# Attention of a differential-attention and mixture-of-experts block, rewritten on 32-row groups of TensorE, with maxima ahead of exponentials in each slot

## The chip, the cores and the metric
The kernel runs on one core of a Trainium2 chip. The metric is the device time of one execution in microseconds (us), the median of several runs. One execution was taken by the profiler; all rows of the trace come from it.

## What is computed
Input x is 32 sequences of 256 tokens with 128 features. Attention has 16 heads of width 8 with two query and key sets, and values of width 16; its output is added to x and normalised. Then a feed-forward stage follows (a shared part and the best 2 of 8 experts, hidden width 512), which this change leaves as it is.

```python
q1, q2, k1, k2 = heads(q1_w), heads(q2_w), heads(k1_w), heads(k2_w)   # 16 heads of 8
v = heads(v_w)                                                        # 16 heads of 16
att1 = softmax(where(causal, q1 @ k1.T / sqrt(8), -inf))
att2 = softmax(where(causal, q2 @ k2.T / sqrt(8), -inf))
lam = exp(sum(lambda_q1 * lambda_k1)) - exp(sum(lambda_q2 * lambda_k2)) + LAMBDA_INIT
y = (att1 - lam * att2) @ v
y = (y - mean(y)) / sqrt(var(y) + EPS) * (1 - LAMBDA_INIT)            # per head
x = layernorm(x + y @ c_w)
x = layernorm(x + ffn(x))
```

## The kernel before
Each engine has its own program, written out by hand and tied to the others by semaphores. A loop runs over the sequences n; each sequence has two octets o = 2n + g of 8 heads, and an octet has 12 items: 4 units u by 3 kinds (two quads and their shared upper part). Two passes over the scores are made. The first (`max_scores`, L618) finds each row's maximum with the queries in front, the second (`exp_scores`, L642), an octet later, makes the transposed scores, from which the exponential is taken. Both have the causal half only: of 256 x 256 scores a block of 128 x 256 and one of 128 x 128.

float32 precision is reached by splitting numbers in a rounded high part and a rest: a weight product is three matmuls (`product3`, L594), and queries and keys are stacked in 32 rows a head, 24 of them being high and low parts of the 8 features, and one more for the row's maximum (`round_proj` L345 on ScalarE, `stack` L450 on VectorE). `project` (L601) makes such a stack for a quad and one of q or k, 8 times a sequence. To use matmuls over all 128 partitions the stacks are spread by DMA to block diagonals with zeros around them (`spread`, L217, on SyncE's queue, four DMAs of 128 KB each time), so that one head is picked out of four.

`maximum` (L494, VectorE) reduces an item from one of three PSUM banks. `shift` (L659) transposes the maxima on TensorE, and `add_shift` (L460) adds them to the query stack. `exponentials` (L369, ScalarE) reads one of two banks of 512 columns into `probs`; `mask` (L280, GpSimd) zeroes what lies above the diagonal; `attend` (L670) sums values with these weights, four heads beside each other on quarter columns of the array; `save_y`, `transpose_y` (L689) and `scale_y` (L465) bring the sums back to tokens in rows and divide. `centre_heads` and `scale_heads` (L294, L303, GpSimd) normalise each head, with a power of -0.5 at L309; then come `transpose_heads`, `project_out` (L711), `residual` and `normalize`.

TensorE's order is in `iteration` (L719): in each of 12 steps one item of maxima of octet o and one of exponentials of octet o - 1, each behind its wait for its bank; then the weighted sums, shift and projections for octet o + 1, then the first four exponentials of octet o. The middle sequences run in a hardware loop (`loop`, L193).

The banks and the order of one step:

```python
    max_bank, exp_bank, t_bank = (banks[0], banks[1], banks[4]), banks[2:4], banks[7]
...
                    for j in range(ITEMS):
                        if cur:
                            max_scores(o, g, j)
                        if old and EARLY + j < ITEMS:
                            exp_scores(o - 1, 1 - g, EARLY + j)
```

## Time and profile before

| | us |
|---|---|
| median of 3 runs | 1928.25 |
| lowest, highest | 1924.20, 1928.58 |
| the profiled execution | 1927.43 |
| its span, first to last instruction | 1925.7 |
| TensorE busy (matmuls) | 1644.6 (85%) |
| TensorE weight loads busy | 1380.2 (72%) |
| VectorE busy | 1372.9 (71%) |
| ScalarE busy | 1096.7 (57%) |
| GpSimd busy | 1057.8 (55%) |
| mean granted TensorE clock | 0.942 |

Attention fills the span up to about 1324 us, the feed-forward stage the rest. Engines: PE is TensorE's matmuls, PEld its weight loads, DVE VectorE, ACT ScalarE, POOL GpSimd, SP SyncE, whose queue (SPq) issues the DMAs. Busy time is that of instructions on an engine; matmuls are pipelined, so that their start-to-start distance tells more than their length. A shape such as 128*32 is partitions by columns of the array that a matmul uses. Behind a row, in brackets, stands the idle time of the engine ahead of it and what ended it.

### The profile page before, as it was taken

To read this page: it belongs to the slowest core of one execution; us is meant where nothing else is said; L and a number is where in the kernel's file an instruction comes from. 1 tells how busy PE (TensorE), PEld (TensorE's weight loads), DVE (VectorE), ACT (ScalarE), POOL (GpSimd) and SP (SyncE) were. 2 spreads that over 40 slices of the span, in tenths; PEclk is the share of its full clock that TensorE was granted. 3 is DMA by queue.
4 is the path that set the end of the run, shared out by engine and by line. 5 is a ranking of instruction groups with operands and counts; after the bars stand their busy time and mean duration, and the time that the engine had idled before them with its cause. 6 is when DMAs were issued, how large, how long until landed. Compare 5 with 4: busy or idle time off the path is not lost. (4 is left out here: it accounts for less than half of the span.)

```text
span 1925.7 us, 44510 instructions
## 1 busy us (share of the span) xinstructions
PE 1644.6 (85%) x14195; PEld 1380.2 (72%) x14195; DVE 1372.9 (71%) x2994; ACT 1096.7 (57%) x1820; POOL 1057.8 (55%) x1400
## 2 busy tenths in 40 slices
PE   4999999999999999999999999983555659999940
PEld 4888888888888888888888888872444547777730
DVE  7777778787878788787878788762444456666655
ACT  1556555565656555565656565552444438888844
POOL 3365546554565546554565556553666644555566
PEclk9999999999999999999999999996788779999975
DMA  2223232222223232322223232324544455666626
GB/s 43 62 52 74 60 74 52 67 66 60 65 52 74 60 74 52 69 64 62 63 52 73 60 74 52 72 47 124 157 126 146 142 183 192 227 228 228 225 95 203
DMA packets 131670, 190.15 MB, mean 99 GB/s; under 512 B 17973, under 2 KB 77287, under 8 KB 125594
## 3 DMA queue, kind: packets, MB, share of 16 engines
q1 hardware_dynamic: 122522, 172.51, 32.8%
q0 software_dynamic: 9088, 16.94, 2.6%
q8 instruction: 26, 0.43, 0.1%
q14 instruction: 34, 0.28, 0.0%
HBM read 86.17 MB, written 37.92 MB: 64 GB/s over the span
## 5 line engine op out<-in xcount | busy, mean ns | idle before, releaser
L288 POOL TENSOR_SCALAR_AFFINE_SELECT probs<-probs 128x256 f32<-128x256 f32 (+1 forms) x768 | 370.0, 500 | 522.6 <-ACT probs L372 515.7
L372 ACT ACTIVATE probs<-bank 128x512 f32<-128x512 f32 x768 | 451.1, 597 | 165.6 <-PE bank L653 160.5
L505 DVE TENSOR_REDUCE maxima<-bank 128x2 f32<-128x512 f32 (+1 forms) x768 | 481.1, 684 | 23.1 <-PE bank L640 17.6
L653 PE MATMUL bank<-q_diag,k_stack 128*128 128x256 f32 (+1 forms) x2048 | 410.3, 307 | 13.3 <-ACT probs L372 12.9
L631 PE MATMUL bank<-k_diag,q_stack 128*128 128x256 f32 (+1 forms) x2048 | 372.7, 291 | 5.5 <-DMA k_diag<-k_stack 3.1
L653 PEld LDWEIGHTS bank<-q_diag,k_stack 128*128 128x128 f32 x2048 | 300.0, 194 | 25.1 <-issue 16.3
L631 PEld LDWEIGHTS bank<-k_diag,q_stack 128*128 128x128 f32 x2048 | 299.0, 192 | 23.2 <-DVE maxima L505 9.1
L1409 DVE TENSOR_TENSOR h_lo<-h,h_hi 128x512 fp32r<-128x512 f32 x220 | 158.5, 721 | 176.2 <-ACT h_hi L1218 176.1
L640 PE MATMUL bank<-causal,ident_bf 128*128 128x256 bf16 (+1 forms) x768 | 246.3, 321 | 0.0
L1140 POOL DMA_INDIRECT y_dram<-y_row,xin x156 | 153.5, 984 | 137.3 <-DVE y_row L1367 95.4
L684 PE MATMUL bank<-probs,v_aug 128*32 128x256 f32 (+1 forms) x4096 | 195.3, 332 | 1.5 <-POOL probs L288 1.5
L349 ACT ACTIVATE rounded<-bank,pat 128x512 fp32r<-128x512 f32 x128 | 99.5, 777 | 152.0 <-PE bank L599 152.0
L597 PE MATMUL bank<-xT_hi,w_lo 128*128 128x256 f32 x512 | 168.9, 330 | 9.6 <-DVE k_stack L456 7.2
L309 POOL TENSOR_TENSOR y_mean<-y_rstd,neg_half 128x32 f32<-128x32 f32 x32 | 174.9, 5466 | 2.7
L357 ACT ACTIVATE y_sb<-bank 128x512 f32<-128x512 f32 x128 | 76.6, 598 | 168.9 <-PE bank L684 168.9
L463 DVE TENSOR_TENSOR q_stack<-bank,q_stack 128x512 fp32r<-128x512 f32 x128 | 82.5, 686 | 125.1 <-PE bank L666 125.1
L1119 POOL DMA_INDIRECT xs_dram<-rec,slot_i x128 | 131.0, 1023 | 67.3 <-issue 39.0
L684 PEld LDWEIGHTS bank<-probs,v_aug 128*32 128x32 f32 x4096 | 115.8, 110 | 66.1 <-issue 12.7
L456 DVE SCALAR_TENSOR_TENSOR q_stack<-bank,pat,rounded 128x512 fp32r<-128x512 f32 x128 | 93.8, 751 | 78.2 <-ACT rounded L352 78.2
L599 PE MATMUL bank<-xT_hi,w_hi 128*128 128x256 f32 x512 | 145.0, 283 | 0.0
L598 PE MATMUL bank<-xT_lo,w_hi 128*128 128x256 f32 x512 | 145.0, 283 | 0.0
L1218 ACT ACTIVATE h_hi<-h 128x512 fp32r<-128x512 f32 x220 | 139.1, 632 | 7.0
(207 smaller groups left out, 3042.4 us busy)
## 6 DMA issues: line engine op xcount, KB each, us to landing
w_block<-w_dram SPq DMA_DIRECT2D x39, 1024.0 KB, 5.0
k_diag<-k_stack SPq DMA_DIRECT2D x256, 128.0 KB, 2.3
q_diag<-q_stack SPq DMA_DIRECT2D x256, 128.0 KB, 2.4
xin<-xs_dram SPq DMA_DIRECT2D x39, 260.0 KB, 4.6
rec<-x_dram SPq DMA_DIRECT2D x16, 512.0 KB, 6.5
w_dram<-fw_stage SPq DMA_DIRECT2D x8, 1024.0 KB, 6.1
w_block<-y_dram SPq DMA_DIRECT2D x16, 512.0 KB, 4.2
x_in<-in_attn_x SPq DMA_DIRECT2D x32, 128.0 KB, 2.2
```

Source lines behind the costliest of these rows:

```text
L288: nc.gpsimd.affine_select(out=v, in_=v, compare_op=ALU.is_ge, fill=0.0, base=0, pattern=[[0, v.shape[1]], [1, P]], channel_multiplier=-1). ...
L309: nc.gpsimd.tensor_tensor(y_mean[:], y_rstd[:], neg_half[:], ALU.pow).then_inc(pool_step, 1)
L372: nc.scalar.activation(probs[g][:, j, :], exp_bank[j % 2][:], ACT.Exp, scale=SCALE).then_inc(exp_done, 1)
L505: nc.vector.reduce_max(dst, src, AX.X).then_inc(max_done, 1)
L597: mm(dst, a_lo, b_hi, start=first, stop=False, skip_group_check=True)
L598: mm(dst, a_hi, b_lo, start=False, stop=False, skip_group_check=True)
L631: mm(bank[:, at:at + w], q_stack[g][:, a, m, qt * P:(qt + 1) * P], k_diag[g][:, a, u, m * T:m * T + w], start=(k == 0), stop=False, skip_g ...
L640: mm(dst, ident_bf[:], mask, start=False, stop=True, skip_group_check=True).then_inc(max_ready, 1)
L653: last = mm(bank[:, at:at + w], k_stack[g][:, a, m, kt * P:(kt + 1) * P], q_diag[g][:, a, u, m * T + q0:m * T + q0 + w], start=(k == 0), s ...
L684: last = mm(y_bank[q][32 * u:32 * u + 32, m * T + q0:m * T + q0 + w], v_aug[:, kt, 4 * quad + u, :], rhs, start=(kt == 0), stop=(kt == 1))
L1140: nc.gpsimd.indirect_dma_start(y_dram[:], bass.IndirectOffsetOnAxis(ap=x[:, k, C:C + 1].bitcast(I32), axis=0), y_row[b % 2][:, k, :], None ...
L1409: nc.vector.tensor_sub(h_lo[c % 4][:], h[c % 4][:], h_hi[c % 4][:]).then_inc(lo_done, 1)
```

## The change
Attention is rewritten; the feed-forward stage has only its banks named in another way.

- Queries and keys get one projection each for the whole sequence (`project(n, j)`). ScalarE takes the high part, VectorE the rest, both go to DRAM (three writes), and four reads bring them back as stacks of 24 rows a head at partitions 32u. No block diagonals: a score matmul uses the 24 rows of its head (25 with the maximum's row), that is, one 32-row group of the array.
- A sequence has 12 slots of two items. Slot s of pass i makes maxima of sequence i and exponentials of sequence i - 1. The two items of a slot lie in neighbouring row groups and their matmuls alternate between them. TensorE first waits for the maxima's banks, makes the maxima's matmuls and their causal masks, then waits for the exponential of the slot before and makes the exponentials' matmuls.
- The exponentials have one pair of banks, read by one instruction of 1024 columns; GpSimd's masks are 12 a sequence.
- The maxima of an octet are transposed by two matmuls to 16 rows, saved by ScalarE and sent to the query stack by DMA.
- The two softmax results are combined before division (`combine`), values are centred through their weights, so that the mean of a head needs no pass, and the variance is scaled to match.
- The loops are written out in Python: no hardware loop.

```diff
+        pairs = [ctx.enter_context(nc.psum_tensor(f"pair{i}", [P, 2, 512], F32)) for i in range(4)]
+        banks = [pairs[i // 2][:, i % 2, :] for i in range(8)]
...
+    max_bank, exp_pair = (banks[0][:, 0, :], banks[0][:, 1, :], banks[1][:, 0, :]), banks[2]
+    y_bank, m_bank, n_bank = banks[3][:, 0, :], banks[3][:, 1, :], banks[1][:, 1, :]
...
+            def spread(n, j):
+                part = parts_dram[n % 2, j]
+                for r in range(3):
+                    sp.wait_ge(*((part_done, 2 * n + j + 1) if r == (1, 2)[j] else (part_hi_done, 2 * n + j + 1)))
+                    sp.dma_start(part[r], (part_lo if r == (1, 2)[j] else part_hi)[j][:].bitcast(F32)
+                                 ).then_inc(parts_out[j], 16)
+                sp.wait_ge(parts_out[j], 48 * (n + 1))
+                wait(sp, exp_ready, 2 * SLOTS * (n - 2))
+                rows = part.rearrange("r (u d g) x -> u r d g x", u=UNITS, g=QUADS)
                 for u in range(UNITS):
...
+                    sp.dma_start((q_stack, k_stack)[j][n % 3][32 * u:32 * u + ROWS].bitcast(F32), rows[u]
+                                 ).then_inc(stack_in[n % 3], 16)
+            def send_shift(n, o):
+                sp.wait_ge(shift_saved, 2 * n + o + 1)
+                sp.dma_start(q_stack[n % 3][ROWS:P:32, 2 * o:2 * o + 2, :].bitcast(F32), shift_rows[o][:].bitcast(F32)
+                             ).then_inc(shift_in[o], 16)
...
+                for s in range(SLOTS):
+                    if s == 9 and live(i + 3):
+                        sp.wait_ge(xT_ready, i + 2)
+                        sp.dma_start(x_in[(i + 3) % 2][:], x_t[i + 3]).then_inc(x_in_loaded[(i + 3) % 2], 16)
+                    if s == 1 and live(i - 3):
+                        wait(sp, z_done, i - 3)
+                        sp.dma_start(x_res[:], x_t[i - 3]).then_inc(x_res_loaded, 16)
+                    if s == 2 and live(i - 1):
+                        send_shift(i - 1, 1)
+                    if s == 6 and live(i + 1):
+                        spread(i + 1, 0)
+                    if s == 8 and live(i):
+                        send_shift(i, 0)
+                    if s == 8 and live(i + 1):
+                        spread(i + 1, 1)
...
+            def exponential(n, s):
+                act.wait_ge(exp_ready, 2 * (SLOTS * n + s + 1))
+                wait(act, y_ready, QUADS * n + (2 * (s // 6) - 2))
+                nc.scalar.activation(probs[s // 6][:, s % 6].rearrange("p b q -> p (b q)"),
+                                     exp_pair[:].rearrange("p b q -> p (b q)"), ACT.Exp, scale=SCALE
+                                     ).then_inc(exp_done, 1)
...
+            def combine(n, g):
+                c = QUADS * n + g
+                dve.wait_ge(yt_ready, c + 1)
+                v = m_bank.rearrange("p (m t u c) -> p m t u c", m=2, t=NQT, c=32)
+                own = slice(4 * g, 4 * g + 4)
+                if g == 0:
+                    wait(dve, heads_done, n - 1)
+                nc.vector.reciprocal(ratio_den[:], v[:, 1, :, :, DV]).then_inc(combine_step, 1)
+                dve.wait_ge(combine_step, 4 * c + 1)
+                nc.vector.tensor_mul(ratio[:], v[:, 0, :, :, DV], ratio_den[:]).then_inc(combine_step, 1)
+                nc.vector.tensor_copy(den_eps[n % 2][:, :, own], v[:, 0, :, :, DV])
+                dve.wait_ge(combine_step, 4 * c + 2)
+                nc.vector.tensor_mul(ratio[:], ratio[:], neg_lam[:, own].unsqueeze(1).broadcast_to([P, NQT, UNITS])
+                                     ).then_inc(combine_step, 1)
+                dve.wait_ge(combine_step, 4 * c + 3)
+                nc.vector.tensor_mul(y_two[:], v[:, 1, :, :, 0:DV],
+                                     ratio[:].unsqueeze(3).broadcast_to([P, NQT, UNITS, DV])).then_inc(combine_step, 1)
+                dve.wait_ge(combine_step, 4 * c + 4)
+                nc.vector.tensor_add(y_one[n % 2][:, :, own, :], v[:, 0, :, :, 0:DV], y_two[:]).then_inc(combined, 1)
...
+            def scores(n, s):
+                o, j = s // 6, s % 6
+                parts = []
+                if live(n):
+                    for b in range(2):
+                        for a in range(2 if j < 4 else 4):
+                            parts.append((a, 2 * b, "max", b, 2 * (j % 2) + b))
+                if live(n - 1):
+                    for b in range(2):
+                        for a in range(4 if j in (2, 3) else 2):
+                            parts.append((a, 2 * b + 1, "exp", b, 2 - 2 * (j % 2) + b))
+                c = 2 * (SLOTS * n + s)
+                if live(n):
+                    if s == 0:
+                        pe.wait_ge(stack_in[n % 3], 16 * 8 * (n // 3 + 1))
+                    wait(pe, max_done, c - 1)
+                for a, _, kind, b, u in sorted(parts):
+                    if kind == "max":
+                        r = slice(32 * u, 32 * u + ROWS)
+                        q, k = q_stack[n % 3], k_stack[n % 3]
+                        g, m, w = (2 * o + j // 2, a, T) if j < 4 else (2 * o + a // 2, a % 2, P)
+                        at = m * T + (P if j < 4 else 0)
+                        mm(max_bank[(c + b) % 3][:, a * w:(a + 1) * w], q[r, g, at:at + P], k[r, g, m * T:m * T + w],
+                           start=(a == 0), stop=False, skip_group_check=True)
+                if live(n):
+                    for b in range(2):
+                        if j < 4:
+                            dst = max_bank[(c + b) % 3].rearrange("p (m k) -> p m k", k=T)[:, :, P:T]
+                        else:
+                            dst = max_bank[(c + b) % 3].rearrange("p (a k) -> p a k", k=P)
+                        mm(dst, ident_bf[:], causal[:].unsqueeze(1).broadcast_to([P, dst.shape[1], P]),
+                           start=False, stop=True, skip_group_check=True).then_inc(max_ready, 1)
+                if live(n - 1):
+                    if j == 0:
+                        pe.wait_ge(shift_in[o], 16 * n)
+                    wait(pe, exp_done, SLOTS * (n - 1) + s)
+                for a, _, kind, b, u in sorted(parts):
+                    if kind == "exp":
+                        r = slice(32 * u, 32 * u + ROWS + 1)
+                        q, k = q_stack[(n - 1) % 3], k_stack[(n - 1) % 3]
+                        both = j in (2, 3)
+                        g, m, w = (2 * o + a // 2, a % 2, P) if both else (2 * o + j // 4, a, T)
+                        at = m * T + (P if both else 0)
+                        last = mm(exp_pair[:, b, a * w:(a + 1) * w], k[r, g, at:at + P],
+                                  q[r, g, at:(m + 1) * T], start=(a == 0), stop=(a == (3 if both else 1)),
+                                  skip_group_check=True)
+                        if a == (3 if both else 1):
+                            last.then_inc(exp_ready, 1)
...
+            turn_x(0)
+            project(0, 0)
+            project(0, 1)
+            values(0)
+            turn_x(1)
+            for i in range(B + 4):
+                for s in range(SLOTS):
+                    if live(i) or live(i - 1):
+                        scores(i, s)
+                    if s == 0 and live(i - 2):
+                        attend(i - 2, 2)
+                        transpose_y(i - 2, 1)
+                    if s == 1 and live(i - 1):
+                        shift(i - 1, 1)
+                    if s == 2 and live(i - 2):
+                        attend(i - 2, 3)
+                        transpose_y(i - 2, 2)
+                    if s == 3 and live(i + 1):
+                        values(i + 1)
+                    if s == 4 and live(i + 1):
+                        project(i + 1, 0)
+                    if s == 4 and live(i - 2):
+                        transpose_y(i - 2, 3)
+                    if s == 6 and live(i + 1):
+                        project(i + 1, 1)
+                    if s == 6 and live(i - 3):
+                        transpose_heads(i - 3)
+                    if s == 7 and live(i):
+                        shift(i, 0)
+                    if s == 8 and live(i - 1):
+                        attend(i - 1, 0)
+                    if s == 8 and live(i + 2):
+                        turn_x(i + 2)
+                    if s == 9 and live(i - 3):
+                        project_out(i - 3)
+                    if s == 10 and live(i - 1):
+                        attend(i - 1, 1)
+                        transpose_y(i - 1, 0)
```

## Rows read from the trace of the kernel before

**Rows 1.** The page's slices: 40 of equal length, PE busy and granted clock in tenths.
```profile
PE   4999999999999999999999999983555659999940
...
PEclk9999999999999999999999999996788779999975
```

**Rows 2.** Windows: length, busy us (count) of PE, weight loads, DVE, ACT, POOL; clock, DMA, GB/s.
```profile
610.80:1279.21 668.41, 644.48 (x6460) 556.15 (x6459) 532.18 (x1156) 394.96 (x646) 366.63 (x544) 1.00 0.27 63
```

**Rows 3.** Groups of instructions by form, 48 to 1300 us; then PE's waits, 562 to 1202.
```profile
L372 ACT ACTIVATE probs<-bank 128x512 f32<-128x512 f32 x768 | 451.1, 597 | 165.6 <-PE bank L653 160.5
L505 DVE TENSOR_REDUCE maxima<-bank 128x2 f32<-128x512 f32 x504 | 333.8, 683 | 8.0 <-PE bank L640 2.8
...
L309 POOL TENSOR_TENSOR y_mean<-y_rstd,neg_half 128x32 f32<-128x32 f32 x31 | 169.5, 5466 | 2.6
...
L288 POOL TENSOR_SCALAR_AFFINE_SELECT probs<-probs 128x512 f32<-128x512 f32 x256 | 162.4, 634 | 32.5 <-ACT probs L372 29.8
...
PE bank L694 <- DVE q_stack L456: 12.5, 32, 0.6
```

**Rows 4.** Timeline, 601 to 605 us: start, length, engine, line, shapes, count.
```profile
600.62 1.09 ACT L372 ACTIVATE probs<-bank 128x512 f32<-128x512 f32 x2 [0.65 <-PE bank L653]
...
601.37 0.47 PE L653 MATMUL bank<-q_diag,k_stack 128*128 128x256 f32 x2 [0.38 <-ACT probs L372]
...
601.88 1.29 ACT L372 ACTIVATE probs<-bank 128x512 f32<-128x512 f32 x2 [0.17 <-PE bank L653]
...
602.65 0.64 PE L653 MATMUL bank<-q_diag,k_stack 128*128 128x128 f32 x4
...
604.04 0.28 PE L597 MATMUL bank<-vw_hi,xT_lo 128*128 128x256 f32 x1
...
604.16 0.28 PE L598 MATMUL bank<-vw_lo,xT_hi 128*128 128x256 f32 x1
```

**Rows 5.** Timeline of PE, 612 to 622 us.
```profile
612.57 0.28 PE L599 MATMUL bank<-xT_hi,w_hi 128*128 128x256 f32 x1
612.78 1.51 PE L684 MATMUL bank<-probs,v_aug 128*32 128x256 f32 x32
614.21 1.09 PE L666 MATMUL bank<-ident,maxima 128*128 128x128 f32 x8
...
620.26 1.06 PE L715 MATMUL bank<-cw,yT 128*128 128x128 f32 x8
621.07 0.93 PE L653 MATMUL bank<-q_diag,k_stack 128*128 128x128 f32 x6
```

**Rows 6.** Timeline of the start, all engines.
```profile
2.94 2.20 PEld L583 LDWEIGHTS bank<-one,pat_row 1*128 1x128 f32 x10 [2.94 <-DVE one L422]
...
22.97 0.23 ACT L342 ACTIVATE lam_sum<-lam_sum 128x32 f32<-128x32 f32 x1 [20.90 <-DVE lam_sum L441]
...
32.40 0.50 PEld L631 LDWEIGHTS bank<-k_diag,q_stack 128*128 128x128 f32 x2 [2.18 <-DVE q_stack L456]
```

**Rows 7.** Timeline of DVE's scaling of one quad in the tail.
```profile
1302.16 0.26 DVE L470 RECIPROCAL y_rden<-bank 128x16 f32<-128x16 f32 x1 [10.05 <-PE bank L694]
1302.45 0.24 DVE L473 TENSOR_TENSOR y_rden<-y_rden,neg_lam 128x4 f32<-128x4 f32 x2
```

**Rows 8.** DMA issues of the whole span: size each, median us from issue to landing.
```profile
w_block<-w_dram SPq DMA_DIRECT2D x39, 1024.0 KB, 5.0
...
w_dram<-fw_stage SPq DMA_DIRECT2D x8, 1024.0 KB, 6.1
...
out<-y_row SPq DMA_DIRECT2D x16, 256.0 KB, 2.5
```

**Rows 9.** Timeline of the end of attention.
```profile
1292.67 2.44 ACT L372 ACTIVATE probs<-bank 128x512 f32<-128x512 f32 x4 [0.17 <-PE bank L653]
...
1323.42 0.35 SPq L228 DMA_DIRECT2D x_dram<-x  x1
```

**Rows 10.** Window in the feed-forward stage, columns as in rows 2.
```profile
1500.00:1550.00 50.00, 33.21 (x171) 26.00 (x171) 31.98 (x92) 21.66 (x37) 31.93 (x35) 0.81 0.36 113
```

More of the change, by code:

```diff
@@ L265, in _ @@
+            sp.wait_ge(x1_stored, 16 * B)
         @block.gpsimd
@@ L599, in product3, with turn_x @@
                 return mm(dst, a_hi, b_hi, start=False, stop=True, skip_group_check=True)
-            def project(o, g, j):
-                quad = 2 * g + j % 2
-                bank, m0 = proj_bank[j % 2], (2 if j < 2 else 0)
-                wait(pe, stack_done, 4 * o + j - 1)
+            def turn_x(n):
+                pe.wait_ge(x_in_loaded[n % 2], 16 * (n // 2 + 1))
+                wait(pe, nT_saved, n - 4)
+                if n == 1:
+                    pe.wait_ge(xT_saved, 1)
+                for k in range(NQT):
+                    last = nc.tensor.transpose(m_bank[:, k * P:(k + 1) * P], x_in[n % 2][:, k, :], ident[:])
+                last.then_inc(xT_ready, 1)
@@ L659, in shift @@
[L659 to L676 removed]
+                pe.wait_ge(xT_saved, n + 1)
@@ new lines, in shift @@
+            def shift(n, o):
+                pe.wait_ge(max_done, 2 * (SLOTS * n + 6 * (o + 1)))
+                if o == 0:
+                    wait(pe, v_saved, upto(n + 1))
+                else:
+                    wait(pe, z_done, n - 2)
+                for k in range(NQT):
+                    last = nc.tensor.transpose(n_bank[0:4 * UNITS, k * P:(k + 1) * P],
+                                               maxima[n % 2][:, k, o].rearrange("p u g m -> p (u g m)"), ident[:])
+                last.then_inc(shift_ready, 1)
@@ L696, in transpose_y @@
+            def transpose_y(n, g):
+                pe.wait_ge(y_saved, QUADS * n + g + 1)
+                if g == 0:
+                    wait(pe, xT_saved, upto(n + 3))
+                else:
+                    pe.wait_ge(combined, QUADS * n + g)
+                for k in range(4):
+                    last = nc.tensor.transpose(m_bank[:, k * P:(k + 1) * P], y_sb[g % 2][:, k * P:(k + 1) * P],
+                                               ident[:])
                 last.then_inc(yt_ready, 1)
-            transpose_x(0)
@@ L699, in _ @@
[L699 to L701 removed]
             def transpose_heads(n):
[L704 removed]
+                pe.wait_ge(heads_done, n + 1)
+                wait(pe, combined, QUADS * upto(n + 1))
                 for i in range(NQT):
                     for k in range(2):
[L707 removed]
+                        last = nc.tensor.transpose(m_bank[:, (2 * i + k) * P:(2 * i + k + 1) * P],
```

776 lines of the change are left out of this document (292 added, 484 removed).

## The prediction
> **What bounds the kernel now.** I read the slices first: TensorE (PE) is busy nine tenths in 27 of 40 slices at a granted clock of 1.0, then comes a slower last part with the feed-forward stage [rows 1]. The change touches only the first part. There the long reciprocal power of GpSimd (5.47 us) runs once per sequence, and from its start at 610.80 to its start at 1279.21 are 17 sequences: 668.41 / 17 = 39.3 us a sequence. In that stretch PE is busy 644.5 us (96%), VectorE (DVE) 532.2 (80%), ScalarE (ACT) 395.0, GpSimd (POOL) 366.6 [rows 2]. PE waits for little: in 16 sequences 12.5 us for the stacks of DVE, its longest wait in total [rows 3]. So PE's own instruction stream sets 39.3 us.
>
> What does one instruction cost there? A weight load and a 256-column matmul follow the last pair after 0.12 us, and so do 128-column ones: four lie in 0.64 us, a single one is 0.28 long, (0.64 - 0.28) / 3 = 0.12. Below 256 columns the weight load sets the pace [rows 4]. So 64 score pairs for the maxima, 64 for the exponentials, 48 for projections, 6 for values cost 182 x 0.12 = 21.8 us, and the rest is 24 masks, four quads of weighted sums at 1.43 us each (32 matmuls on quarter columns, 612.78 to 614.21), and transposes of 0.12 us (eight in 1.09 us, the last 0.28 long) [rows 5].
>
> **The change, part by part.** Projections: 8 of 6 pairs become 2 of 6, so 36 x 0.12 = 4.3 us less PE work. ACT's and DVE's roundings (8 of each) fall to 2 and 2. The shift loses its 16 full transposes of 128 columns (16 x 0.12 = 1.9 us) for 4 (0.5 us), and the 4 additions of 0.69 us on DVE go. The two-part variance without a mean saves DVE and POOL passes that no one waits for now. Masks (3.7 us: 16 x 0.12 + 8 x 0.22, the wide ones put at just under twice the others), values (0.7), sums (5.7), y transposes (1.6), head transposes and output product (1.3) stay, though exponentials and their masks come in pairs of banks.
>
> Score pairs stay 128 a sequence with the same columns, but each uses 24 or 25 partitions of one 32-row group, and neighbours in the queue alternate between two groups. No row of before shows row groups. Upper bound: no overlap, 0.12 us each; ten loads of 1 partition took 2.20 us at the start, 0.22 each, no less than the 0.12 of full ones later [rows 6], so few rows alone save nothing. Lower bound: pairs side by side, 0.06. The nearest rows are those of the quarter-column sums. Eight output-product matmuls of the same type on the whole array, 128 columns, take 0.81 us (620.26 to 621.07), 0.10 each; 16 of 128 and 16 of 256 columns would so take 4.8 us alone and 1.2 in four quarters. They took 1.43, of which 0.1 is the entry told below: 1.33 / 1.2 = 11% more [rows 5]. So I take 0.06 x 1.11 = 0.067. The Trainium skill (TensorE: Matmul & The Clock Gate, "Packing small matmuls") states 3.07 times for four row groups; by an estimate from it a pair would be 0.078 each and a sequence about 1 us longer than below. No row here shows it.
>
> New too: the array changes its shape between row groups (scores), the whole array (masks) and quarters (sums). Entering the sums the next start came after 0.21 us where 0.12 was due (612.57 to 612.78): 0.1 us a change [rows 5], some 44 a sequence, three a slot at least. Bounds: 0, and 0.3 (nothing shows a start later than that). The Trainium skill (TensorEngine Tiling, "Key Properties") says a change of tiling mode drains TensorE; the row agrees that something is paid, and 0.1 is what the sum takes.
>
> The new order matters through ACT. There is one pair of banks for exponentials; a slot's exponential matmuls wait until the last slot's exponential has been read. Queued behind that wait on PE are these matmuls and then everything else of the slot and the next maxima; DVE waits for the latter. A 512-column exponential takes 0.597 us, a 32-column one 0.23 [rows 3, 6], so 1024 columns take 0.23 + 992 x 0.00076 = 1.0 (upper bound 2 x 0.6). Hand-over PE to ACT is 0.04 us (601.84 to 601.88), back 0.15 (600.62 + 0.60 to 601.37) [rows 4]. So from the end of one slot's exponential matmuls to the next start at least 1.19 us pass. In them PE has the other work O of the slot and the next slot's maxima M = 4 x 0.067 + 2 x 0.12 + 0.2 = 0.71 (1.18 in slots 4, 5, 10, 11: 8 x 0.067 + 2 x 0.22 + 0.2). Exponential matmuls E: 0.37 issued, 0.5 if waited for with their latency; 0.64 and 0.77 in slots 2, 3, 8, 9. A step is the larger of 1.19 + E waited and O + M + E issued:
> slot 0 to 1: sum and transpose 1.43 + 0.41 + 0.2 = 2.04, step 3.12; 1 to 2: 1.96 (ACT); 2 to 3: 3.39; 3 to 4: values 0.72, 2.27; 4 to 5: project 0.72 and transpose 0.41, 2.68; 5 to 6: 1.69 (ACT); 6 to 7: 0.72 + 0.5, 2.28; 7 to 8: 1.96 (ACT); 8 to 9: sum and x 1.79, 3.14; 9 to 10: output product 0.81, 2.36; 10 to 11: 3.59; 11 to 0: 1.69 (ACT). Sum 30.1 us.
>
> DVE adds two stalls. Its new combination of a quad is six small dependent operations, 1.7 us by the step of 0.29 us in the old one (1302.16 to 1302.45) [rows 7]. In slot 5 it does two maxima (0.68 each at most [rows 3], 1.3), a combination (1.7) and then the low part (0.7 + 0.1) for which PE's second projection waits in slot 6: 3.8 us after the masks of slot 5, where PE arrives after 0.37 + 1.69: 1.75 us lost. In slot 7 maxima, variance (1.4) and low part end after 3.5, PE's sum arrives at 2.3: 1.2 us lost. Slots in all: 33.1 us. DVE's own work is some 26 us, POOL's some 18 (masks 8 x 0.63 + at most 4 x 1.27, power 5.5, two passes), ACT's some 18: none sets it.
>
> **The DMA chain** is a second ring. Stacks now go through DRAM: three writes of 256 KB, a wait for all, four reads of 192 KB, for k and for q; the next sequence's slot 0 waits for all eight reads. On SP's queue the second round stands behind the first and behind the send of the shift rows, which waits for ACT after the exponential of slot 8. That exponential's matmuls end 0.71 + 0.5 + the steps 0 to 8 (19.35 + 1.75) = 22.3 us after slot 0 began; + 0.04 + 1.0 + 0.4 (shift copy) + 0.35 (issue, as the last store's) = 24.1. Writes: a 1024 KB write lands in 6.1 us, a 256 KB one in 2.5; so 768 KB in about 5.0 (bounds 2.5, all at once, and 3 x 2.5). Reads: 1024 KB in 5.0 at rows of 8 KB; 768 KB in about 4.3 (bounds 2.5 and 4 x 2.5) [rows 8]. Total 33.4 us. The two rings are equal, so I take 34 us a sequence, half a us for what they do to each other.
>
> **Ends.** Before, first maxima at 32.40 [rows 6], the last store issued at 1323.42 + 0.35, about 28.7 us after the last exponential (1292.67 + 2.44) [rows 9]. After: setup drops the zeroing and copies but has two DMA rounds, so it stays about 33.5; the first sequence has only maxima, about 26 us up to the stacks of the next; 31 sequences of P; one with exponentials only, 26; a tail of 30. In all 59.5 + 31 P + 56. The profiled execution is 1927.4 us with a span of 1925.7, and 0.8 below the median: time = 1927.4 - 1323.8 + 115.5 + 31 P = 719.1 + 31 P. For P = 34: 1773. Break-even is P = 39.0.
>
> **Rivals.**
> A. Row groups do not overlap (0.12 each): the same steps give 35.7 + stalls 1.4 + 0.6 = 37.7 us (DMA ring 37.1), 1888 us. For it: weight load sets the pace now, and loads of both groups may share a path. Against: quarters do overlap. Chance 0.2. A clock drop lands in the same place: PE would be busy about 78%; rows show 1.00 at 96% and 0.81 at 66% [rows 2, 10]; on 25 us of PE work 0.81 costs some 4 us. That is in this case.
> B. Slower: shape changes. At 44 a sequence every 0.1 us more costs 4.4 us. Without overlap they decide from 0.1 + 1.3 / 44 = 0.13 us each, with overlap from 0.23. At 0.2 without overlap P = 42.1, 2024 us. For it: the only row that shows such a change shows it dearer than nothing. Chance 0.14.
> C. DMA pieces land one after the other (17.5 instead of 9.3 us): P = 42, 2021 us. Chance 0.04.
> D. DMA at its lower bounds (33.4 - 4.3 = 29.1) and shape changes for nothing (33.1 - 4.4 = 28.7): P = 29.1, 1621 us; halfway there 1690. Chance 0.05.
> Forecast, P 32 to 36 (1711 to 1835): 0.55; the rest, 0.02, near no change.
>
> **How the numbers follow.** Predicted 1773. The range takes A with its spread up to break-even, and D's edge: 1690 to 1925, leaving B, C and half of D outside. 0.3% (6 us) is about what can be told from no change. Faster 0.78, same 0.04 (the edge of A), slower 0.18 (B, C).
>
> **What would show it.** Starts of neighbouring score matmuls 0.06 to 0.08 us apart, or 0.12 (A). PE's exponential matmuls wait for ACT in slots 1, 5, 7, 11; PE waits for DVE's low parts by some 3 us a sequence; PE's first maxima of a sequence wait a little for the stack DMAs, much in C. The power of POOL repeats every 34 us. Gaps of 0.2 us and more around the masks would be B. A granted clock well under 1.0 would be the clock part of A. The forecast is wrong if the period is bound by something not listed, such as POOL's masks behind the 5.5 us power, or fetching unrolled code.

## The result, and the profile after

The changed kernel takes 2403.57 us (median of 4 runs, 2389.46 to 2415.85) where before takes 1928.41: a ratio of 1.2467, with an interval of 1.2397 to 1.2538. Forecast were 1773 us and a range up to 1925: wrong in sign, and outside the range. By the prediction's own formula, time = 719.1 + 31 P (P being the time of one sequence in attention), the measured time is P = 54.3 us, in place of 34. The P of every kernel below is worked out that way.

The page's slices of the changed kernel, beside [rows 1]:
```profile
PE   2677767777777678877887666788756557899970
...
PEclk9976666866677666677667667876667778999995
```
and a window of 1000 us inside its attention, columns as in [rows 2]:
```profile
200.00:1200.00 1000.00, 760.95 (x5004) 417.27 (x5006) 444.47 (x1156) 317.91 (x430) 324.33 (x298) 0.68 0.18 66
```
Every slice of attention has lost: PE is busy 76% instead of 96%, and at a granted clock of 0.68 instead of 1.00. Two things have gone wrong, idle time and clock. The waits of PE between 600 and 1200 us (us in total, times, longest), to compare with the 12.5 us of [rows 3]:
```profile
PE pair L609 <- DMA k_stack<-parts_dram: 130.4, 11, 15.1
PE pair L553 <- DVE part_lo L429: 8.2, 11, 0.8
PE pair L630 <- ACT probs L354: 3.0, 11, 0.3
```
One wait holds nearly all, 11.9 us each time, once a sequence: the first maxima of a sequence wait for the stacks. PE's timeline shows it twice, one period apart (in brackets the idle time ahead):
```profile
626.97 0.80 PE L609 MATMUL pair<-k_stack,q_stack 24*128 24x256 f32 x4 [13.51 <-DMA k_stack<-parts_dram]
...
681.46 0.79 PE L609 MATMUL pair<-k_stack,q_stack 24*128 24x256 f32 x4 [13.23 <-DMA k_stack<-parts_dram]
```
681.46 - 626.97 = 54.5 us is the period of this sequence. The DMA queue of SP in the same period says what fills it:
```profile
652.79 2.87 SPq L215 DMA_DIRECT2D q_stack<-parts_dram  x4
658.45 0.59 SPq L221 DMA_DIRECT2D q_stack<-shift_rows  x1
659.08 0.92 SPq L209 DMA_DIRECT2D parts_dram<-part_hi  x2
660.04 0.47 SPq L209 DMA_DIRECT2D parts_dram<-part_lo  x1
668.24 2.86 SPq L215 DMA_DIRECT2D k_stack<-parts_dram  x4
```
This is the forecast's DMA ring (a chain that starts with a sequence's first maxima and ends with those of the next), link by link. From the start at 626.97 to the end of the shift rows' issue at 659.04: 32.1 us (forecast 24.1). From there until the writes have landed and the reads start: 9.2 (forecast 5.0). From the reads' issue to PE's start: 13.2 (forecast 4.3). Together 54.5 instead of 33.4. And two windows in which only reads are under way:
```profile
656.00:658.00 2.00, 2.00 (x17) 1.23 (x20) 1.74 (x3) 1.17 (x2) 2.00 (x2) 0.50 0.20 86
...
676.00:678.00 2.00, 0.00 (x0) 0.00 (x0) 0.00 (x0) 0.00 (x0) 0.00 (x0) 0.50 0.20 86
```
Four reads are in flight and the sixteen DMA engines are busy 0.20 of the time at 86 GB/s: about what three of sixteen would show (0.19). Reads of 768 KB at 86 GB/s take 9.1 us. In the second window every compute engine is idle: all wait for these reads.

The clock is the other loss. PE restarts at 626.97 and is then busy without a gap:
```profile
627.00:630.00 3.00, 3.00 (x18) 1.48 (x22) 1.61 (x5) 0.90 (x1) 0.00 (x0) 0.50 0.01 4
...
636.00:639.00 3.00, 3.00 (x20) 1.41 (x22) 1.59 (x4) 1.63 (x3) 0.80 (x2) 0.50 0.00 0
639.00:642.00 3.00, 3.00 (x28) 1.43 (x22) 0.34 (x1) 0.00 (x0) 1.52 (x2) 0.76 0.03 11
642.00:645.00 3.00, 3.00 (x28) 2.17 (x27) 2.86 (x10) 1.67 (x3) 1.09 (x1) 1.00 0.00 0
651.00:654.00 3.00, 3.00 (x16) 1.98 (x15) 0.96 (x3) 0.00 (x0) 1.18 (x2) 0.50 0.44 170
```
3.00 of 3.00 us busy, and yet the granted clock is 0.50 (1.2 GHz) for some 13 us; it reaches 1.00 (2.4 GHz) at about 641 and is at 0.50 again at 651.

Four theories. Reads: those from DRAM use 3 of 16 DMA engines, and so their ring sets the period. Clock: the stall cools the array (the granted clock falls to 0.50), and score matmuls of 24 rows neither hold the clock nor warm it. Order: parting maxima and exponentials by the masks, so that only two row groups are side by side, is the loss. Shape changes: rival B. The expectations name them by letters: A is the reads; R says that the clock falls only because PE waits; G that score matmuls of few rows don't hold it, however busy PE is. Their B, that row groups and shape changes keep PE slow, is wider than the prediction's rival B.

### The profile page after: what moved, and what is told of

Read it like the earlier page. It is cut to its first block and busy times, and to the rows that moved or that the text cites. A ratio compares the mean times of both kernels' runs of the same rounds, so it can differ in the third digit from the quotient of the medians.

```text
span 2401.2 us, 30480 instructions
## 1 busy us (share of the span) xinstructions
PE 1726.7 (72%) x10601; PEld 1045.7 (44%) x10601; DVE 1124.0 (47%) x2790; ACT 898.2 (37%) x1340; POOL 914.7 (38%) x885
## 5 line engine op out<-in xcount | busy, mean ns | idle before, releaser
L445 DVE TENSOR_REDUCE maxima<-pair 128x2 f32<-128x512 f32 (+1 forms) x768 | 493.9, 685 | 909.8 <-PE pair L617 907.4
L354 ACT ACTIVATE probs<-pair 128x1024 f32<-128x1024 f32 x384 | 393.6, 1025 | 1165.9 <-PE pair L630 1165.6
L272 POOL TENSOR_SCALAR_AFFINE_SELECT probs<-probs 128x512 f32<-128x512 f32 (+1 forms) x384 | 302.8, 789 | 1216.7 <-ACT probs L354 1216.4
L609 PE MATMUL pair<-k_stack,q_stack 24*128 24x256 f32 (+1 forms) x2048 | 269.9, 370 | 419.4 <-DMA k_stack<-parts_dram 411.9
L609 PEld LDWEIGHTS pair<-k_stack,q_stack 24*128 24x128 f32 x2048 | 184.4, 235 | 517.0 <-DMA k_stack<-parts_dram 419.8
L667 PE MATMUL pair<-probs,v_aug 128*32 128x512 f32 (+1 forms) x2048 | 316.0, 760 | 3.9 <-DVE part_lo L429 2.0
L630 PE MATMUL pair<-q_stack,k_stack 25*128 25x128 f32 (+1 forms) x2048 | 269.9, 372 | 15.9 <-ACT probs L354 14.6
L630 PEld LDWEIGHTS pair<-q_stack,k_stack 25*128 25x128 f32 x2048 | 188.2, 239 | 161.0 <-issue 148.1
L617 PE MATMUL pair<-causal,ident_bf 128*128 128x256 bf16 (+1 forms) x768 | 218.4, 375 | 0.0
L285 POOL TENSOR_TENSOR y_rstd<-y_veps,neg_half 128x32 f32<-128x32 f32 x32 | 173.6, 5424 | 2.2 <-DVE y_veps L477 2.2
```

The source lines that it names most:

```text
L272: nc.gpsimd.affine_select(out=v, in_=v, compare_op=ALU.is_ge, fill=0.0, base=0, pattern=[[0, v.shape[1]], [1, P]], channel_multiplier=-1). ...
L285: nc.gpsimd.tensor_tensor(y_rstd[:], y_veps[:], neg_half[:], ALU.pow).then_inc(y_rstd_done, 1)
L354: nc.scalar.activation(probs[s // 6][:, s % 6].rearrange("p b q -> p (b q)"), exp_pair[:].rearrange("p b q -> p (b q)"), ACT.Exp, scale=SC ...
L445: nc.vector.reduce_max(dst, src, AX.X).then_inc(max_done, 1)
L609: mm(max_bank[(c + b) % 3][:, a * w:(a + 1) * w], q[r, g, at:at + P], k[r, g, m * T:m * T + w], start=(a == 0), stop=False, skip_group_che ...
L617: mm(dst, ident_bf[:], causal[:].unsqueeze(1).broadcast_to([P, dst.shape[1], P]), start=False, stop=True, skip_group_check=True).then_inc( ...
```

## The experiments

**1. Reads on more engines.** The same bytes to the same places, with the dimension of 8 in front of that of 3:
```diff
-                rows = part.rearrange("r (u d g) x -> u r d g x", u=UNITS, g=QUADS)
+                rows = part.rearrange("r (u d g) x -> u d r g x", u=UNITS, g=QUADS)
```


> The changed kernel, with one edit: in each 32-row group the 24 rows of a head's stack are ordered by feature first and part second, for queries and keys alike (the product is the same sum). The DRAM side of each of the eight stack reads then has an outermost dimension of 8 where it had 3. Theory A (the stack reads run on 3 of the 16 DMA engines, 74 GB/s, and this ring through DRAM sets the time): a round of four reads falls from 10.6 us to 4 or 5, PE's wait for the stacks in slot 0 from 13.5 us to under 3, the granted clock in attention from 0.7 to over 0.9, a sequence from 54.3 us to about 36 (33 to 40): 1835 us (1740 to 1960). Theory B (the row groups and changes of shape keep PE slow and its clock low, the DMA wait only fills what is left): the wait falls, but the clock stays about 0.7 and a sequence takes 45 us or more: over 2110 us.

Measured: 2013.78 us (2004.77 to 2031.26), ratio 1.0488 (1.0440 to 1.0537), P = 41.8. That swap of two letters takes back 390 us of 475. Rows of its DMA queue:
```profile
642.80 0.46 SPq L209 DMA_DIRECT2D parts_dram<-part_lo  x1
645.49 3.06 SPq L215 DMA_DIRECT2D k_stack<-parts_dram  x4
```
PE's wait between 600 and 1200 us:
```profile
PE pair L609 <- DMA k_stack<-parts_dram: 47.4, 14, 5.4
```
and a window in which the q reads run:
```profile
640.00:643.00 3.00, 3.00 (x20) 0.75 (x14) 0.52 (x1) 1.20 (x2) 3.00 (x1) 0.60 0.50 159
```
Share 0.50 and 159 GB/s, so eight engines of sixteen. The reads take 8.9 us (645.49 to PE's start at 654.40) instead of 13.2; the k writes land 2.2 us after the last one's issue instead of 7.7 (668.24 - 660.51), as the q reads ahead of them are over sooner; PE's stretch from its start at 612.31 to the end of the shift rows' issue at 641.79 is 29.5 us instead of 32.1. 4.3 + 5.5 + 2.6 = 12.4 us, against the 12.5 by which P fell. That the reads cost this much is shown. It isn't all: 36 us a sequence and a clock over 0.9 were expected, and 41.8 and 0.78 came; PE still waits for stacks in most sequences.

The Trainium skill (DMA: Bandwidth & Descriptors, "Why a DMA increments its semaphore by 16 and not by 1") states that a transfer is spread over the largest number up to 16 that divides the outermost dimensions of both sides. By it a source of 3 x 8 and a target of 24 partitions give 3 engines, and 8 in front gives 8. The shares of 0.20 and 0.50 agree.

**2. Reads of 24 contiguous rows.** On top of that, the parts lie in DRAM with feature ahead of part, so that each read is one contiguous piece:
```diff
-    parts_dram = nc.dram_tensor("parts_dram", [2, 2, 3, P, 2 * T], F32, kind="Internal").ap()
+    parts_dram = nc.dram_tensor("parts_dram", [2, 2, UNITS * HS, 3, QUADS * 2 * T], F32, kind="Internal").ap()
...
+                rows = [part[HS * u:HS * u + HS].rearrange("d r x -> (d r) x") for u in range(UNITS)]
```


> As the first run, but the parts are written to DRAM so that the 24 rows of a head lie one behind the other, and each read is 24 rows of 8 KB on both sides. Theory A (the number of DMA engines of a read is one that divides the outermost dimension of both sides): 12 engines, DMA share near 0.75 while only reads run, a round 1 to 2 us shorter, PE's wait for the stacks from 4 us to about 2, a sequence 39 us, 1930 us (1880 to 1980). Rival (DRAM latency or the issue of the four reads, 2.7 us, sets a round): share about 0.5 as before and 2010 us within 1%.

Measured: 1997.55 us (1990.39 to 2004.09), ratio 1.0390 (1.0351 to 1.0429), P = 41.2. Four reads are issued in 1.56 us instead of 3.06. The share rises as expected for twelve engines, but the time is that of the rival. PE waits 22.8 us for stacks in the same 600 us, half of experiment 1's, and gets only 0.5 us a sequence for it. A window with q reads alone, and a long one:
```profile
662.00:664.00 2.00, 2.00 (x14) 0.77 (x16) 1.22 (x3) 1.28 (x2) 2.00 (x1) 0.50 0.81 176
...
200.00:1200.00 1000.00, 922.99 (x6598) 517.00 (x6595) 584.40 (x1519) 417.19 (x567) 433.83 (x395) 0.78 0.32 90
```
PE is busy 92%, at clock 0.78. The ring still closes where PE waits, in 11 sequences of these 600 us, but its slow link is another: from PE's start at 762.35 to the shift rows' issue at 794.35 are 32.0 us, to the k reads 3.9 more, to PE's next start at 804.88 another 6.7. The reads are 2.2 us shorter than in experiment 1, PE's link at the low clock is 2.5 longer.

**3. Keeping PE busy through the stall.** The changed kernel, with idle matmuls ahead of the wait for the stacks (and the wait for the maxima's bank ahead of them):
```diff
+                            for _ in range(110):
+                                mm(max_bank[c % 3][:, 0:T], ident_bf[:],
+                                   causal[:].unsqueeze(1).broadcast_to([P, 2, P]), start=True, stop=True)
```


> The changed kernel, with 110 idle matmuls (identity by mask, 256 columns, into the bank that the next maximum overwrites; no result of them is used) ahead of slot 0's wait for the stacks, from sequence 2 on: PE stays busy for the 13.5 us in which it would stand. Theory A: the low clock is a consequence of the wait; with the gap filled the clock stays at 1.0, the part of the ring that lies on PE (slots 0 to 4, then 6 to 8) shrinks by some 6 to 9 us, the DMA part stays: a sequence about 46 us (44 to 49), 2145 us (2080 to 2240). Theory B: work on row groups lets the clock fall by itself; the clock is low again a few us after slot 0 begins and the time stays within 2% of 2403 or grows.

Measured: 2327.77 us (2322.30 to 2344.08), ratio 1.2117 (1.2068 to 1.2166), P = 51.9. Idle work that adds nothing to the output makes the kernel 2.4 us a sequence faster, at a clock of 0.85 in the window 200 to 1200, where it was 0.68. That lies between the two theories' ranges: A gave some 8 us. One part of the reason is that the 110 idle matmuls last 12.2 us at full clock and sometimes outlast the wait: those from 705.03 keep PE until 717.14, though DMA has been at a share of 0.00 from 714 on. The run is a lower bound of what the clock is worth.

**4. The same with the reads mended.** Experiment 1 with 35 idle matmuls in slot 0 and 6 in slot 6.


> The first run's kernel (rows by feature first) with idle matmuls, whose results are not used, in both places where PE stood in it: 35 ahead of slot 0's wait for the stacks (4 us) and 6 in slot 6 ahead of the wait for the first low part. Theory R (the clock falls because PE waits): attention is at 1.0 nearly throughout, a sequence takes 36 us (34 to 38), about 1835 us. Theory G (score matmuls of 24 rows in turn over row groups do not hold the clock up, however busy the rows show PE): the clock still falls behind slots 5 to 7 and stays under 0.9 in attention; a sequence takes 39 us or more, over 1930 us.

Measured: 1972.85 us (1950.39 to 2000.57; spread too wide for an interval), P = 40.4, clock 0.94 in the window: the clock of theory R, the time of G. All four lie under experiment 1's lowest, by medians 41 us. The trace shows more than the time does. From 668 to 842 the clock is 1.00 throughout, and a sequence repeats every 37.5 us:
```profile
712.14 0.50 PE L613 MATMUL pair<-k_stack,q_stack 24*128 24x256 f32 x4 [1.16 <-DMA k_stack<-parts_dram]
...
735.46 0.58 SPq L221 DMA_DIRECT2D q_stack<-shift_rows  x1
741.49 2.72 SPq L215 DMA_DIRECT2D k_stack<-parts_dram  x4
749.68 0.50 PE L613 MATMUL pair<-k_stack,q_stack 24*128 24x256 f32 x4 [1.08 <-DMA k_stack<-parts_dram]
```
```profile
712.00:749.00 37.00, 34.76 (x309) 21.62 (x309) 24.00 (x62) 16.84 (x23) 17.48 (x16) 1.00 0.30 95
```
From PE's start to the end of the shift rows' issue are 23.9 us, where the forecast has 24.1 and the changed kernel 32.1. So that link was right at full clock, and its excess is the clock's. The two transfer links, 5.5 and 8.2, still stand over the forecast's 5.0 and 4.3.

**5. Which work holds the clock up?** Experiment 1 with scores over all 128 partitions instead of 24 or 25, in the same order and number. Its output is not the reference's: a score is the sum of four heads. The stacks' unused rows are zeroed at the start, and the exponential's scale is 0, so that all weights are 1:
```diff
-                        r = slice(32 * u, 32 * u + ROWS)
+                        r = slice(0, P)
...
-                        r = slice(32 * u, 32 * u + ROWS + 1)
+                        r = slice(0, P)
...
-                                     exp_pair[:].rearrange("p b q -> p (b q)"), ACT.Exp, scale=SCALE
+                                     exp_pair[:].rearrange("p b q -> p (b q)"), ACT.Exp, scale=0.0
```


> The first run's kernel with its score matmuls over all 128 partitions instead of one 32-row group; same count, columns and banks. The scores are those of four heads summed, so the output is not the reference's; the exponential's scale is zero to keep them finite. What it takes away is the row groups: no two score matmuls side by side and no change of the array's shape ahead of the masks. Each pair then costs 0.12 us, about 7 us more PE work a sequence. Theory R: the wait for the stacks is as long, the clock falls as before, a sequence takes 45 us or more (over 2110 us). Theory G: the clock in attention rises to 0.9 or more, and that pays for the work: 38 to 42 us, 1900 to 2020 us.

Measured: 2002.15 us (1997.99 to 2005.14), ratio 1.0398 (1.0377 to 1.0420), P = 41.4, in the range of theory G. Experiment 1 first, in a stage where PE waits 0.27 and 0.76 us at 631 to 633:
```profile
631.00:634.00 3.00, 1.97 (x11) 1.80 (x12) 2.60 (x8) 1.64 (x3) 1.74 (x3) 0.69 0.26 91
634.00:637.00 3.00, 3.00 (x16) 1.81 (x16) 0.88 (x2) 0.00 (x0) 0.54 (x1) 0.50 0.47 179
637.00:640.00 3.00, 3.00 (x22) 1.81 (x24) 2.65 (x7) 2.08 (x4) 1.82 (x2) 0.50 0.38 123
```
The same stage with 128 rows, where PE is idle 0.14 and 0.53 us between 632 and 635, and the end of its stall:
```profile
632.00:635.00 3.00, 2.33 (x17) 1.82 (x17) 2.90 (x10) 2.29 (x3) 0.87 (x2) 1.00 0.24 91
635.00:638.00 3.00, 3.00 (x25) 2.40 (x24) 2.09 (x4) 1.20 (x2) 1.51 (x3) 1.00 0.49 179
...
659.00:662.00 3.00, 3.00 (x30) 1.80 (x23) 0.57 (x4) 0.73 (x1) 0.64 (x1) 0.94 0.02 5
```
With 24 rows the clock goes to 0.50 at a short gap, and stays there for 8 us in which PE is fully busy. With 128 rows gaps somewhat shorter leave it at 1.00, and only the long wait (6.7 us, up to 656.14) lowers it, from which the clock is back within some 4 us of work; the mean clock in 200 to 1200 is 0.91 instead of 0.78. This bears out that in this order 24 rows hold the clock less well. Rows and values changed together here, though, and no run parts them. And neither a gap nor 24 rows are enough to lose the clock: experiment 4 kept it over gaps of 1.0 and 1.2 us, and experiment 7, with four row groups at once, stands idle 1.54 us in this window and keeps 1.00:
```profile
639.00:642.00 3.00, 1.46 (x15) 1.23 (x14) 2.68 (x8) 0.85 (x1) 1.64 (x2) 1.00 0.43 167
```
That the time hardly falls has its place too: PE waits 142.3 us in 25 times for stacks (200 to 1200), 5.7 each, instead of 3.4. PE's link of the ring is little shorter (613.62 to 641.83, 28.2 us instead of 29.5), as the scores themselves take longer, and the k writes behind it take 6.2 instead of 3.7. At full clock the slots from 2 to 6 take 11.1 us (620.68 to 631.81) where experiment 1's take 10.4 (619.76 to 630.17): in this order two row groups side by side save only that much.

**6. The order alone.** The changed kernel with both waits first, all scores of a slot in one interleaved run over four row groups, and the masks behind:
```diff
+                if live(n - 1):
+                    if j == 0:
+                        pe.wait_ge(shift_in[o], 16 * n)
+                    wait(pe, exp_done, SLOTS * (n - 1) + s)
                 for a, _, kind, b, u in sorted(parts):
...
-                for a, _, kind, b, u in sorted(parts):
```


> The changed kernel, with both waits ahead of a slot and the matmuls of maxima and exponentials taken in turn over all four row groups, the two masks behind them. Theory A (the DMA ring sets the time): the order within a slot hardly matters, 2403 us within 1.5%. Rival C (the order with two waits costs on PE): faster by 3% or more, under 2330 us.

Measured: 2258.08 us (2255.95 to 2259.39), ratio 1.1726 (1.1707 to 1.1746), P = 49.6, outside the 1.5% expected and in the range of the other case (there called rival C: the order costs PE time). I had taken DMA alone for the bound; but PE's slots from the start to the shift rows are a link of that same ring, so shorter slots shorten it: 25.3 us (636.74 to 662.00) instead of 32.1, of which the k writes take back 2.2. P falls by 4.7 us. This kernel's timeline has single matmuls where maxima (L613) and exponentials (L621) alternate:
```profile
641.77 0.46 PE L613 MATMUL pair<-k_stack,q_stack 24*128 24x256 f32 x1
641.78 0.46 PE L621 MATMUL pair<-q_stack,k_stack 25*128 25x256 f32 x1
641.78 0.46 PE L613 MATMUL pair<-k_stack,q_stack 24*128 24x256 f32 x1
641.78 0.46 PE L621 MATMUL pair<-q_stack,k_stack 25*128 25x256 f32 x1
```
Four row groups start within 0.01 us of one another. Row groups do overlap, which refutes rival A.

**7. Both.** Experiments 1 and 6 together.


> Both edits, of the first and the third run: rows by feature first, and matmuls over four row groups in turn. Theory A: with the ring opened the order within a slot can show; four groups side by side save PE up to 2 us a sequence against the first run, but masks and maxima wait for the exponential, which costs about 1 us in each slot that ACT bounds: within 3% of the first run, either way. Theory B: over 2110 us as in the first run.

Measured: 1924.51 us (1921.21 to 1929.59, 10 runs), ratio 0.9995 (0.9985 to 1.0004), P = 38.9: before's time, and more than the 3% off experiment 1 that was expected. The two edits take back all 475 us that the change cost, 390 by the reads, the last 89 by the order. PE still waits 75.6 us in 15 times for stacks between 600 and 1200.

**8. Waits first, order kept.** Experiment 1 with both waits ahead of the maxima, but maxima, masks and exponentials in the changed kernel's order.


> The first run's kernel (rows by feature first), with both waits of a slot ahead of its matmuls but the matmuls in the changed kernel's order: maxima, masks, exponentials. It splits the 89 us between the first run (2014) and the fourth (1925). If the gain came from four row groups side by side, this kernel has none of it and its maxima wait for the exponential as well: 2014 to 2060 us. If it came from the place of the waits, it is near 1925 us.

Measured: 2222.28 us (2201.39 to 2232.65), ratio 1.1536 (1.1454 to 1.1617), P = 48.5, 208 us slower than experiment 1 and outside both expectations. Its longest total of PE's waits between 600 and 1200:
```profile
PE pair L613 <- ACT probs L354: 43.7, 49, 1.2
```
Maxima that need nothing of ACT now stand behind the exponential of the last slot, and the clock over 200 to 1200 falls from 0.78 to 0.68. So for this order the late wait of its own is a gain. With the same early waits experiment 7 is 298 us faster than this one.

**9. Neighbours in one row group.** Experiment 1, but sorted so that matmuls of the same row group follow each other:
```diff
-                for a, _, kind, b, u in sorted(parts):
+                for a, _, kind, b, u in sorted(parts, key=lambda p: (p[3], p[0])):
```


> The first run's kernel with the matmuls of a slot sorted so that all of one item come first, then all of the other: neighbours lie in the same row group nearly throughout. If row groups side by side give the 0.06 to 0.07 us a matmul seen after the change, starts are 0.12 apart here (0.24 at the low clock), PE has 7 us more work a sequence, part of it inside the ring: 2100 to 2200 us. If the alternation gives nothing, 2014 us within 1%.

Measured: 2019.69 us (2009.17 to 2030.37), ratio 1.0511 (1.0468 to 1.0554), P = 42.0: no difference from experiment 1, the second of the two expectations. Experiment 1's slot, then this one's:
```profile
619.76 0.50 PE L609 MATMUL pair<-k_stack,q_stack 24*128 24x256 f32 x4
620.20 0.39 PE L617 MATMUL pair<-causal,ident_bf 128*128 128x256 bf16 x2
```
```profile
619.49 0.51 PE L609 MATMUL pair<-k_stack,q_stack 24*128 24x256 f32 x4
619.93 0.39 PE L617 MATMUL pair<-causal,ident_bf 128*128 128x256 bf16 x2
```
Four maxima matmuls and the change to the masks take 0.44 us either way. The prediction's cadence of 0.067 and its 0.1 for the change make 0.37.

**10. Scores in one block, not alternated.** Experiment 8, but in each slot all exponentials' matmuls, then all maxima's, then the masks.


> The kernel with reads on eight engines, both waits first, and in each slot the exponentials' matmuls, then the maxima's, then the masks: nothing on the whole array lies between the two score blocks any more, and ACT's next exponential can start before maxima and masks. It differs from the kernel with four row groups side by side in one thing alone, the alternation of the two blocks' matmuls. If that one gains through early exponentials and one change of shape less, this kernel comes within 1.5% of its 1925 us (1900 to 1955), with waits for the exponential of some 0.7 us a slot. If the gain is the side-by-side running of four row groups, the scores of a slot take 0.86 us here where they take 0.43 there, 12 x 0.43 = 5 us a sequence at full clock, which gives 2080 us or more, and the array stays cooler than there. Between 1955 and 2080 both carry it.

Measured: 1932.33 us (1929.25 to 1936.36), ratio 1.0046 (1.0027 to 1.0066), P = 39.1, within 0.4% of experiment 7. Yet it doesn't separate what it was built to separate, as its timeline shows (L614 exponentials, L625 maxima):
```profile
658.38 0.39 PE L614 MATMUL pair<-q_stack,k_stack 25*128 25x256 f32 x2 [2.29 <-DMA k_stack<-parts_dram]
658.39 0.38 PE L625 MATMUL pair<-k_stack,q_stack 24*128 24x256 f32 x2
658.60 0.28 PE L614 MATMUL pair<-q_stack,k_stack 25*128 25x256 f32 x2
658.62 0.27 PE L625 MATMUL pair<-k_stack,q_stack 24*128 24x256 f32 x2
658.82 0.39 PE L633 MATMUL pair<-causal,ident_bf 128*128 128x256 bf16 x2
```
The first maxima, fifth in the program, start at 658.39, before the third exponential at 658.60: matmuls of a free row group don't stand behind one whose group is busy. Eight take 0.44 us, as with the alternation written out, not the 0.86 expected without it. That fits experiment 9 too. What parts the groups in the changed kernel is the masks' matmuls on the whole array between the two blocks: in experiment 8, where nothing is waited for between them, the maxima start at 641.57, the masks at 642.61 and the exponentials, whose groups are free, only at 643.58. Against experiment 8 these masks have moved and the exponentials are issued first: 290 us for the two together. How they share it stays open.

**11. A version that beats both.** Reads of experiment 2, order of experiment 6, and the shift rows sent from ACT's queue, so that they no longer stand between the two rounds on SP's:
```diff
-                        send_shift(i, 0)
...
+                act.dma_start(q_stack[n % 3][ROWS:P:32, 2 * o:2 * o + 2, :].bitcast(F32), shift_rows[o][:].bitcast(F32)
+                              ).then_inc(shift_in[o], 16)
```


> The fastest so far (rows one behind the other in DRAM, shift rows from ACT's queue, four row groups in turn) without its idle matmuls ahead of slot 0's wait. If they only filled a wait, 1826 us within 0.5%. If they hold the clock up for the slots behind, as rows with 1.0 there suggest, a sequence is 1 to 3 us longer: 1860 to 1920 us.

Measured: 1845.05 us (1827.45 to 1851.71), ratio 0.9555 (0.9495 to 0.9615), P = 36.3, between the two expectations. With 24 idle matmuls in slot 0 as well:

> All that should shorten the ring and hold the clock: rows one behind the other in DRAM, the shift rows sent from ACT's queue so that the key parts need not stand behind them, matmuls over four row groups in turn, 24 idle matmuls ahead of slot 0's wait. Theory A: the ring falls under the slots' own time; a sequence takes 35 us (33 to 37), 1804 us (1740 to 1870). If theory G holds, the clock is still under 0.9 and a sequence takes 37 to 38 us, near 1880 us.

Measured: 1826.35 us (1821.15 to 1834.32), ratio 0.9505 (0.9470 to 0.9540), P = 35.7, within theory A's range. The intervals of the two overlap. Its window, and its first waits of PE from 600 to 1200:
```profile
200.00:1200.00 1000.00, 839.91 (x8102) 508.13 (x8098) 649.07 (x1734) 472.95 (x640) 493.02 (x454) 0.89 0.34 96
```
```profile
PE pair L616 <- ACT probs L353: 23.8, 48, 0.9
PE pair L552 <- DVE part_lo L428: 22.9, 15, 1.5
PE pair L669 <- DVE part_lo L428: 11.9, 15, 1.1
PE pair L616 <- DMA k_stack<-parts_dram: 9.6, 6, 2.7
```
So the rewritten attention can be 5% faster than before, once reads, order and queue are mended; what each of them gives here was not run apart. The wait for stacks is short in part because the idle matmuls stand in it: without them it is 41.6 us in 13 times. ACT's exponentials and DVE's low parts are late next.

## Why the prediction was wrong

- **The formula held.** 719.1 + 31 P with the period seen, 54.5, gives 2409 us; the profiled span is 2401.2. Setup, ends and feed-forward were right to about 1%. (The prediction's count of 27 slices at nine tenths is 25 in attention by [rows 1]; nothing rests on it.)
- **The structure held.** The DMA ring was named, with its links in the right order, and it sets the period.
- **The step that failed: the reads.** "768 KB in about 4.3 (bounds 2.5 and 4 x 2.5)" came from whole transfers of 128 partitions [rows 8]. They took 13.2 us, beyond the upper bound of 10. The nearest row was near in bytes and far in shape: each read has an outermost dimension of 3. The miss counts twice, as k's writes stand behind q's reads: 9.2 us instead of 5.0. Undone by the swapped letters of experiment 1, 12.5 us of the 20.3.
- **The second step: the clock.** Slots were priced at full clock, and a drop in rival A at "some 4 us", from busy shares [rows 2, 10]. What a low clock does to the ring's link on PE stood at nothing. A share doesn't carry over: PE was busy 92% in experiment 2 at 0.78, and 96% in before at 1.00. The link from PE's start to the shift rows took 32.1 instead of 24.1 us, and 23.9 in experiment 4's stretch at 1.00; the quad of weighted sums took 2.79 us at 0.50 instead of 1.50.
- **Rival C** had the right place (the transfers, and a long wait of the first maxima), but another cause, pieces that land one after the other, where few engines carried each read. It priced this at 8 us with a chance of 0.04; the ring's two transfer links missed by 13.
- **Rival A** is refuted as to the overlap (experiments 6 and 10). **B** isn't what happened: a block of four scores with its change takes 0.44 us where 0.37 were due, and the one gap of over 0.2 us behind masks is a wait for ACT, 3.0 us in 11 times.
- **At full clock the slots were right.** From slot 2 to slot 6 the forecast has 10.0 us, and experiment 1 takes 10.4 at 1.00. From slot 10 to 11 the forecast has 3.59; the changed kernel's trace, at clock 1.00:
```profile
663.03 0.66 PE L609 MATMUL pair<-k_stack,q_stack 24*128 24x128 f32 x8
...
666.60 0.66 PE L609 MATMUL pair<-k_stack,q_stack 24*128 24x128 f32 x8
```
3.57 us. The 1024-column exponential took 1.025 us where 1.0 was taken. PE's wait for the low part was 0.75 us a sequence in place of about 3: a slower PE gives DVE time. In experiment 11 it is 2.3 ((22.9 + 11.9) / 15), near the forecast.
- **The sum of both.** With reads, order, queue and idle matmuls P is 35.7, at the upper end of the forecast's core of 32 to 36; but that is another kernel, and does not make the forecast right. The prediction priced a kernel in which transfers spread over all engines and the array stays warm.

## What to carry to other kernels

Price a DMA by the shape of its access on both sides, not by its bytes: look at which dimension is outermost, and read the DMA share of a window in which it runs alone (0.20 was three engines of sixteen, 0.50 eight). Price PE at both clocks as soon as a wait of several us comes into its loop, or the work turns to matmuls of few rows. A link of a ring that crosses an engine's own work gets longer with the clock too, so the two losses feed each other: once the reads ran on eight engines, curing more of one alone showed little (experiments 2 and 5), and the clock alone gave 76 us of 475 before that (experiment 3). So read the links of the ring, at a known clock, and not the total time alone (experiment 4).

## What I had not expected of the hardware

- Some 13 us of matmuls with PE recorded busy throughout did not lift the clock from 0.50 while many of them had 24 or 25 rows. In the changed kernel's order the clock fell at a gap of 0.76 us; with 128 rows it stood gaps of 0.5, with idle matmuls ahead gaps of 1.0, and with four row groups at once, in one case, 1.54 us. What decides stays open.
- Idle matmuls can pay: 110 a sequence are worth 76 us in the changed kernel. With 24 in experiment 11 the median is 19 us lower, but the two spreads overlap.
- Matmuls of different row groups started out of the program's order (experiment 10), so alternating them by hand gave nothing; an instruction on the whole array between them ended the overlap (experiment 8).
